# Score matmuls in two column strips of 64 in place of four of 32, and stack loads spread over the passes of a macaron block

**Trace summary.** The page is one execution under the profiler, slowest core; times in us unless marked ns, Lnnn a source line. Parts: engine busy times, 40 slices in busy tenths (PEclk is TensorE's granted clock), DMA queues, the critical chain, the costliest instruction groups (busy, mean ns, idle before and its releaser), DMA issues. The chain is left out here.

```text
span 4174.8 us, 121175 instructions
## 1 busy us (share of the span) xinstructions
PE 3903.6 (94%) x48128; PEld 2219.4 (53%) x48128; DVE 3507.7 (84%) x6453; ACT 2583.5 (62%) x3018; POOL 568.3 (14%) x971
## 2 busy tenths in 40 slices
PE   7999995789999999999999999999999999799999
PEld 6777775234434444444444444444444444388888
DVE  6888885788989889898998989889898999366675
ACT  4444442266767667676777767677676777645544
POOL 3665656100000000000000000000000000011111
PEclk9999998699999999999999999999999999899999
DMA  3333323253031230303203032130312000111211
GB/s 97 100 105 99 102 97 104 30 65 50 7 47 29 28 47 10 47 7 50 42 15 47 7 50 36 19 50 7 47 30 27 20 7 20 39 56 65 70 62 40
DMA packets 160136, 196.02 MB, mean 47 GB/s; under 512 B 22304, under 2 KB 122272, under 8 KB 159776
## 3 DMA queue, kind: packets, MB, share of 16 engines
q1 hardware_dynamic: 159776, 190.31, 20.9%
HBM read 113.98 MB, written 75.50 MB: 45 GB/s over the span
## 5 line engine op out<-in xcount | busy, mean ns | idle before, releaser
L1123 DVE TENSOR_REDUCE b_maxes<-b_banks 128x1 f32<-128x512 f32 x4096 | 2553.9, 683 | 290.1 <-PE b_banks L996 180.9
L1096 ACT ACTIVATE b_probs<-b_banks 128x1024 f32<-128x1024 f32 x2048 | 1985.9, 1021 | 884.9 <-PE b_banks L1053 879.0
L996 PE MATMUL b_banks<-b_k_stack,b_q_stack 96*32 96x512 bf16 x16384 | 1531.8, 388 | 82.3 <-DMA b_k_stack<-qk_dram 41.4
L1053 PE MATMUL b_banks<-b_q_stack,b_k_stack 99*32 99x512 bf16 x16384 | 1294.7, 383 | 44.9 <-issue 42.6
L1013 PE MATMUL b_banks<-b_probs,b_v 128*32 128x512 f32 x8192 | 1095.9, 599 | 7.1 <-issue 6.5
L996 PEld LDWEIGHTS b_banks<-b_k_stack,b_q_stack 96*32 96x32 bf16 x16384 | 493.3, 96 | 978.0 <-issue 425.0
L1053 PEld LDWEIGHTS b_banks<-b_q_stack,b_k_stack 99*32 99x32 bf16 x16384 | 490.2, 97 | 462.4 <-issue 60.6
L974 POOL TENSOR_TENSOR b_shift_parts<-b_shift,b_one 128x16 bf16<-128x16 f32 x64 | 14.3, 223 | 2743.5 <-DVE b_shift L1126 2743.5
L1013 PEld LDWEIGHTS b_banks<-b_probs,b_v 128*32 128x32 f32 x8192 | 276.3, 111 | 197.9 <-issue 14.1
L192 PE MATMUL a_banks<-w_w_hi,a_hT_hi 128*128 128x256 f32 x512 | 147.2, 287 | 4.6 <-DVE a_hT_lo L320 4.5
L192 PE MATMUL c_banks<-w_w_hi,c_hT_hi 128*128 128x256 f32 x512 | 145.6, 284 | 2.1 <-issue 2.1
(11 more groups left out here) (171 smaller groups left out, 4178.4 us busy)
## 6 DMA issues: line engine op xcount, KB each, us to landing
qk_dram<-a_parts SPq DMA_DIRECT2D x16, 1536.0 KB, 5.9
b_q_stack<-qk_dram SPq DMA_DIRECT2D x96, 256.0 KB, 13.3
b_k_stack<-qk_dram SPq DMA_DIRECT2D x96, 256.0 KB, 14.8
v_dram<-a_v_sb SPq DMA_DIRECT2D x16, 1024.0 KB, 4.3
b_v<-v_dram SPq DMA_DIRECT2D x64, 256.0 KB, 3.3
ctx_dram<-b_ctx_sb SPq DMA_DIRECT2D x64, 256.0 KB, 2.5
c_raw<-ctx_dram SPq DMA_DIRECT2D x16, 1024.0 KB, 5.0
b_q_stack<-b_shift_t SPq DMA_DIRECT2D x768, 1.0 KB
```

The lines of the kernel that those rows point to most:

```text
L996: last = pe.matmul(bank_of(place)[VW * c:VW * (c + 1), :], q_stack[0:SR, qat + VW * c:qat + VW * (c + 1)], k_stack[0:SR, kat:kat + CH], st ...
L1053: last = pe.matmul(banks[VW * c:VW * (c + 1), j, :], k_stack[:, kat + VW * c:kat + VW * (c + 1)], q_stack[:, qat:qat + CH], start=True, st ...
L1096: act.activation(probs[:, kb % 2, 2 * half:2 * half + 2, :], banks[:, 2 * half:2 * half + 2, :], ACT.Exp, scale=SCORE_SCALE).then_inc(exp_ ...
L1123: dve.reduce_max(maxes[:, pair, piece:piece + 1], bank_of(place), axis=X).then_inc(freed_s, 1)
```

**Starting point.**

| what | us |
|---|---|
| median of three runs (4175.87 to 4184.85) | 4182.16 |
| the profiled execution, its span | 4176.55, 4174.8 |
| TensorE matmul busy | 3903.6 (94%) |
| VectorE busy | 3507.7 (84%) |
| ScalarE busy | 2583.5 (62%) |
| maxima (line 1123), 4096 of 512 columns | 2553.9 |
| exponentials (line 1096), 2048 of 1024 columns | 1985.9 |
| maxima's scores (line 996), 16384 matmuls | 1531.8 |
| transposed scores (line 1053), 16384 matmuls | 1294.7 |
| product with the values (line 1013), 8192 matmuls | 1095.9 |

**Computes.**

```python
x = x + 0.5 * ffn(layernorm(x))      # 256 -> 1024 -> gelu -> 256, times the sum of normed top-2 gates
x = x + attention(layernorm(x))
x = x + 0.5 * ffn(layernorm(x))

def attention(x):
    q, k, v = proj(Wq, bq), proj(Wk, bk), proj(Wv, bv)       # (B, 16, 2048, 16)
    q, k = rope(q), rope(k)
    attn = softmax(einsum('bhqd,bhkd->bhqk', q, k) * 16 ** -0.5)
    return einsum('bhqk,bhkd->bhqd', attn, v) @ Wo.T + bo
```

**Modification.** Two things change. First, `unit` and `scores` issue two matmuls with 64 stationary columns each in place of four with 32; the product with the values keeps its strips of 32, and the transpose of the maxima its 128 columns. Second, the stack loads of a group are no longer issued in a row: each pass of the group two before it issues three of the twelve, each when TensorE has finished a certain step of that pass (3, 7 and 13). Those of groups 0 and 1 are issued ahead of everything. The loop over groups on the queue of SyncE is written out for that.

```diff
+STRIP = 64
+    PLACES = (3, 7, 13)
...
+            def load_spaced(g, m, qc, places):
...
+                at = (g % RING) * SLOT
...
+                if qc == 0 and places[0] == PLACES[0]:
+                    wait(sp, stack_s, g * LOADS)
+                for place in places:
+                    sp.wait_ge(score_s, m * (KB * 2) + place * 2)
+                    load_rows(g, qc * len(PLACES) + PLACES.index(place), at)
...
             def chunk(m, g, qc):
 
                 last = isinstance(g, int) and g == GROUPS - 1
+                ahead = not (isinstance(g, int) and g >= GROUPS - 2)
+                if ahead:
+                    load_spaced(g + 2, m, qc, PLACES[:2])
                 if not last or qc < QC - 1:
                     store_rows(m + 1)
                 if not (isinstance(m, int) and m == 0):
                     store_ctx(m - 1)
+                if ahead and qc < QC - 1:
+                    load_spaced(g + 2, m, qc, PLACES[2:])
                 if qc == QC - 1 and not last:
                     for piece in range(4):
                         sp.wait_ge(pv_s, m * KB + 4 * piece + 4)
                         load_v(g + 1, piece)
+                if ahead and qc == QC - 1:
+                    load_spaced(g + 2, m, qc, PLACES[2:])
...
-            with sp.Fori(1, GROUPS - 2) as g:
-                load_stacks(g + 2)
+            for g in range(1, GROUPS - 2):
                 for qc in range(QC):
                     chunk(g * QC + qc, g, qc)
...
-                for c in range(QUAD):
-                    last = pe.matmul(bank_of(place)[VW * c:VW * (c + 1), :], q_stack[0:SR, qat + VW * c:qat + VW * (c + 1)],
+                for c in range(0, P, STRIP):
+                    last = pe.matmul(bank_of(place)[c:c + STRIP, :], q_stack[0:SR, qat + c:qat + c + STRIP],
                                      k_stack[0:SR, kat:kat + CH], start=True, stop=True)
...
-                        for c in range(QUAD):
-                            last = pe.matmul(banks[VW * c:VW * (c + 1), j, :], k_stack[:, kat + VW * c:kat + VW * (c + 1)],
+                        for c in range(0, P, STRIP):
+                            last = pe.matmul(banks[c:c + STRIP, j, :], k_stack[:, kat + c:kat + c + STRIP],
                                              q_stack[:, qat:qat + CH], start=True, stop=True)
```

More of the change, by code:

```diff
@@ L897, in _, with load_rows @@
         def _(sp):
-            def load_stacks(g):
-                at = (g % RING) * SLOT
[L900 to L908, removed]
+            def load_rows(g, piece, at):
+                r, which = divmod(piece, 2)
+                stack, part = ((q_stack, Q_PART), (k_stack, K_PART))[which]
+                rows = (g % QC) * (QUAD * HD) + (part[r] * 2 + which) * D
+                src = qk_dram[bass.ds(g // QC, 1), bass.ds(rows, QUAD * HD), :].rearrange("b (j d) t -> d (b j) t", d=HD)
+                dst = stack[HD * r:HD * (r + 1), bass.ds(at, SLOT)].rearrange("p (j t) -> p j t", j=QUAD)
+                sp.dma_start(dst, src).then_inc(stack_s, 16)
+            def load_spaced(g, m, qc, places):
+                at = (g % RING) * SLOT
+                if not isinstance(g, int):
+                    at = sp.snap(at)
+                if qc == 0 and places[0] == PLACES[0]:
[3 more added lines that the diff above has]
+                    load_rows(g, qc * len(PLACES) + PLACES.index(place), at)
             def load_v(g, piece):
@@ L930, in store_ctx @@
                 sp.dma_start(dst, ctx_sb[:, :]).then_inc(ctx_out_s, 16)
-            load_stacks(0)
+            for piece in range(LOADS // 16):
+                load_rows(0, piece, 0)
             for piece in range(4):
@@ L935, in _ @@
             store_rows(0)
+            for piece in range(LOADS // 16):
+                load_rows(1, piece, SLOT)
             def chunk(m, g, qc):
                 last = isinstance(g, int) and g == GROUPS - 1
+                ahead = not (isinstance(g, int) and g >= GROUPS - 2)
+                if ahead:
+                    load_spaced(g + 2, m, qc, PLACES[:2])
                 if not last or qc < QC - 1:
@@ L947, in chunk @@
                         load_v(g + 1, piece)
+                if ahead and qc == QC - 1:
+                    load_spaced(g + 2, m, qc, PLACES[2:])
             for qc in range(QC):
                 chunk(qc, 0, qc)
-                if qc < 2:
-                    load_stacks(1 + qc)
-            with sp.Fori(1, GROUPS - 2) as g:
-                load_stacks(g + 2)
+            for g in range(1, GROUPS - 2):
                 for qc in range(QC):
```

**Outcome.** Slower: a run takes 3.2% more time than it did.

The changed kernel took 4314.85 us (median of 4 runs, 4310.69 to 4316.1) against 4179.01 us before (4 runs): a ratio of 1.0322, 95% interval 1.0304 to 1.034, so 3.2% slower. The profiled execution spans 4312.9 us, 138.1 us more than before.

What follows compares the result with a forecast made beforehand. TensorE was taken to bound the attention stage. 4182 us plus 225 for width changes minus 110 for bursts was given as about 4290; the forecast was 4285 us, 4060 to 4335 in 8 of 10 cases.

Steps and rivals of the forecast that it cites:

- TensorE sets the pace: Attention stage: an undisturbed pass takes TensorE 42.24 us, VectorE's maxima about 40 us, so nothing slower is hidden behind VectorE.
- a faster stream would gain 2 us a pass at most: Attention stage: with VectorE's maxima at about 40 us, anything faster than the 42.24 us pass gains at most 2 us.
- The price of a change, taken from the transpose: Around each product with the values: 64/32 width changes, 32 a pass at 0.11 us, add 3.5 us a pass, 225 us.
- What comes back from the bursts: Attention stage: fifteen bursts of twelve stack loads make 129 us; 110 us of it was expected back.
- the loss of a burst: Passes around a burst of twelve stack loads: 68.5 us extra over eight bursts, 8.6 us each.
- Which part of the change brought it back: Stack loads and scores: spreading the loads, with half the score instructions to fetch, was together expected to return 110 us.
- The way to the other side: Rival at the product: 64/32 changes are free, only the bursts' 110 us go, ending near 4070 us; faster had 0.41.

**Why the prediction was right.**

**The main cause of the slowdown is the change between column strips of 64 and of 32, twice a step around the product with the values.** With all strips at 32 a pass takes 42.24 us, with all at 64 (half of the heads of the product left out, as many columns streamed for as long) it takes 42.24 us, with two changes in each step of 128 keys 46.31 us, with four 49.21 us. The two changes make the step 2.85 us in place of 2.60; 0.25 us times 16 steps times 64 passes is about 256 us, and the passes of the profiles, taken from one mark of GpSimd to the next, show 253.8 us. The Trainium skill, "TensorEngine Tiling (Array Packing)", section "Tiling Modes", says that changing the tiling mode, not just the tile, drains TensorE. The trace agrees: at both changes the next weights are loaded only when their matmuls start, up to 0.42 us later than before, and 0.10 to 0.14 us are lost.

**TensorE sets the pace, so the loss isn't hidden behind VectorE.** This step held. VectorE's maxima cost the same 2553 us, and its wait for TensorE's scores rose from 180.9 to 405.7 us. The page of the profile after puts 900.4 us of idle weight loads down to VectorE freeing banks; with the product at 64 columns too the banks were freed as before and the pass was back at 42.24 us, so that wait was not what ended last. That a faster stream would gain 2 us a pass at most, as the prediction also said, no run tests.

**The price of a change, taken from the transpose.** The prediction held that going between 64 and 32 columns costs what the trace before shows around the transpose of the maxima. The mechanism was right and the term was somewhat too small. The transpose's 128 columns among strips of 32 showed about 0.12 us each way; the sum used 0.11 us, 3.5 us a pass and 225 us in all. Measured were 0.127 us on average, 4.07 us a pass of 32 changes, and 254 us. The two sides differ: about 0.10 us into the product (0.31 us against 0.21 from the start of the group before it) and about 0.14 us out of it (1.00 us against 0.86).

**What comes back from the bursts.** Twelve stack loads in a row stalled TensorE about once in four passes; 110 us were counted to come back. Before, the passes took 123.4 us more than undisturbed ones, and all of it is gone. The prediction took the loss of a burst as one sum, about 8.6 us; it has two parts, a stop and a lower clock behind it. The waits of its matmuls in the attention stage of the kernel before that end by "issue" (the engine waited for nothing that the profile shows) are these (total, times, longest), 78.8 us together, and neither the changed kernel nor the one with the strips of 64 alone has one:

```profile
PE b_banks L1053 <- issue: 42.6, 10, 6.3
PE b_banks L996 <- issue: 29.7, 7, 5.2
PE b_banks L1013 <- issue: 6.5, 2, 3.9
```

Behind such a stop the granted clock fell. One of 3.86 us ended at 1190.54 us, and from 1191 to 1194 us the clock stood at 0.50, the lower of its two levels (1.2 of 2.4 GHz). This is the window from there (width, busy by engine, granted clock, DMA share, GB/s), in which TensorE was never idle and did 40 matmuls, where the 4 us from 1167 on had 68:

```profile
1191.00:1195.00 4.00, 4.00 (x40) 1.88 (x36) 1.78 (x3) 2.02 (x2) 0.00 (x0) 0.58 1.07 119
```

From 832 to 3574 us the missing share of the clock, added up over windows of 8 us, is worth about 44 us before and nothing with the strips of 64 alone: an estimate, and with the 78.8 us it accounts for the 123.4.

The terms come to 254 - 123 = 131 us where 225 - 110 = 115 were forecast, two errors that partly cancel, and 8 us outside the passes make the 138 us between the two profiled executions. The first mark of the stage lies 5.6 us later than before; it lies between 787.8 and 795.3 us in the seven profiles, with either way of loading, and the cause stays open. The prediction's sum as written, 4182 + 225 - 110, gives 4297 us and not the 4290 that stands there; 4285 was forecast and 4314.85 measured. Slower had a chance of 0.55, so the direction was held somewhat likelier and not sure.

**Which part of the change brought it back.** The prediction named both the spreading and the halved score instructions and didn't separate them. Either one suffices. The spreading alone, with strips of 32, made the kernel 113.5 us faster, 4064.55 us against 4178.05; the one burst that still went out in a row stopped TensorE for 4.31 us. The strips of 64 alone, with bursts as before, took 4313.4 us, the same as the whole change; in a burst of theirs TensorE was busy 15.82 of 16 us at a DMA share of 1.04, where the kernel before was busy 0.46 of 4 us at the same share. With strips of 64 everywhere (the product with half of its heads left out) and bursts the passes stayed at 42.24 us too, so it is the smaller number of matmuls, with their weight loads, and not their slower pace. That a stalled TensorE waits for instructions which share the DMA engines with the loads fits this (before, its longest idle times in a burst end by "issue", and the instruction queue of the DMA moved 5.54 MB in the kernel before and 3.44 MB with the strips alone), but the fetch itself was not isolated. So beside the strips of 64 the spread loads were worth nothing, and the strips took away more than twice what they gave.

**The way to the other side.** That a change between 64 and 32 is free, and the transpose's 0.12 us its own, was the rival, with 4 chances in 10 for a faster kernel; the run with four changes a step refutes it, with 0.10 to 0.12 us at each.

**What to carry to other kernels.**

Count how often a TensorE stream changes its column width, not how wide the strips are: with TensorE never idle each change here cost 0.125 us, a little over half of the 0.22 us of a group of 512 columns, and four narrow strips streamed as fast as two wide ones (42.24 us a pass with either). One odd-width instruction already in the trace, such as a transpose, prices it ahead: compare the starts around it with the usual pitch. And where two parts of a change can each cure the same stall, test them apart, since their gains don't add.

**What the runs showed of the hardware.**

The loss differs by what is left behind: about 0.10 us from bf16 strips of 64 into the float32 product, 0.14 us out of it, 0.10 to 0.12 us between bf16 strips. A burst that fills the DMA engines (share 1.02 to 1.08 in windows of 4 us) for some 25 us stopped TensorE, in it or just behind it, for up to 6.3 us at a time with 32-column strips, and not at all with half as many matmuls. Behind one such stop, of 3.86 us, TensorE ran on at a granted clock of 0.50 for about 3 us more.
